# A decoder layer's first microseconds: warm-up data, order of loads, order of the first projections

**Profile.** One profiled execution on the slowest core, in us unless ns is written; L12 is line 12 of the kernel. 1 busy time (PEld: TensorE's weight loads), 2 busy tenths in 40 slices (PEclk: granted clock), 3 DMA queues, 4 the chain that ended last, 5 costly groups with the idle time before them and its releaser, 6 DMA issues.

```text
span 355.8 us, 5990 instructions; the slowest of 8 cores (354.8 to 355.8 us)
## 1 busy us (share of the span) xinstructions
PE 348.5 (98%) x2142; PEld 306.6 (86%) x2142; DVE 312.6 (88%) x634; ACT 201.1 (57%) x351; POOL 83.0 (23%) x57
## 2 busy tenths in 40 slices
PE   8999999999999999999999999999999999999996
PEld 8778788888888888887777689989999999999995
DVE  5898989889898788887799797999999999999973
ACT  3347566765576655754776746544555554455530
POOL 0053455423553224430568300000000000000000
PEclk9999999999999999999999999999999999999999
DMA  6997634446424465114101000101010101100001
GB/s 173 303 245 151 201 98 123 71 132 135 117 68 135 112 166 143 55 37 113 47 5 61 1 2 0 59 31 31 29 32 29 32 29 46 40 34 1 2 0 59
DMA packets 13853, 28.04 MB, mean 79 GB/s; under 512 B 1664, under 2 KB 4480, under 8 KB 13824
## 3 DMA queue, kind: packets, MB, share of 16 engines
q1 hardware_dynamic: 13824, 27.66, 28.6%
HBM read 27.13 MB, written 0.52 MB: 78 GB/s over the span
## 4 chain that ended last, share of the span: by engine, by line
PE 87%; DVE 6%; DMA 3%; issue 2%; SPq 1%; ACT 1%; DVEq 0%
PE bank L449 22%; PE bank L450 22%; PE bank L451 22%; PE bank L536 3%; DMA wv_raw<-wv_in 3%; PE bank L583 2%; PE bank L711 2%; PE bank L564 2%; PE bank L565 2%; PE bank L567 2%; DVE w_f L1189 1%; PE bank L599 1%; PE bank L588 1%; PE bank L578 1%; PE bank L579 1%
## 5 line engine op out<-in xcount | busy, mean ns | idle before, releaser
L802 ACT ACTIVATE w_hi<-w_f 128x1024 fp32r<-128x1024 f32 x48 | 50.9, 1061 | 42.9 <-DVE w_f L1189 41.9
L450 PE MATMUL bank<-xT,w_hi 128*128 128x256 f32 x240 | 67.5, 281 | 0.0
L449 PE MATMUL bank<-xT,w_hi 128*128 128x256 f32 x240 | 67.5, 281 | 0.0
L451 PE MATMUL bank<-xT,w_lo 128*128 128x256 f32 x240 | 67.4, 281 | 0.0
L404 POOL TENSOR_TENSOR wh_lo<-wqk_raw,wh_hi 128x1024 fp32r<-128x1024 f32 x15 | 36.0, 2402 | 109.0 <-ACT wh_hi L802 90.8
L1198 DVE TENSOR_TENSOR w_lo<-w_f,w_hi 128x1024 fp32r<-128x1024 f32 x46 | 54.6, 1213 | 0.5 <-ACT w_hi L802 0.5
L449 PEld LDWEIGHTS bank<-xT,w_hi 128*128 128x128 f32 x240 | 45.3, 189 | 0.5
L450 PEld LDWEIGHTS bank<-xT,w_hi 128*128 128x128 f32 x240 | 45.2, 188 | 0.5
L451 PEld LDWEIGHTS bank<-xT,w_lo 128*128 128x128 f32 x240 | 45.4, 189 | 0.0
L449 PE MATMUL bank<-xT,wh_hi 128*128 128x256 f32 (+1 forms) x132 | 44.1, 334 | 0.5 <-DVE wh_lo L1072 0.3
L451 PE MATMUL bank<-xT,wh_lo 128*128 128x256 f32 (+1 forms) x132 | 44.2, 335 | 0.0
(11 more groups left out here) (153 smaller groups left out, 808.9 us busy)
## 6 DMA issues: line engine op xcount, KB each, us to landing
wqk_raw<-wqk_in SPq DMA_DIRECT2D x16, 512.0 KB, 3.7
wv_raw<-wv_in SPq DMA_DIRECT2D x16, 256.0 KB, 6.5
wo_raw<-wo_in SPq DMA_DIRECT2D x16, 256.0 KB, 4.4
scales_gu<-scales_gu_in SPq DMA_DIRECT2D x16, 256.0 KB, 3.2
packed<-codes_in SPq DMA_DIRECT2D x15, 192.0 KB, 5.9
x<-x_in SPq DMA_DIRECT2D x2, 256.0 KB, 3.0
x_others<-x_in SPq DMA_DIRECT2D x2, 256.0 KB, 9.5
rope_t<-rope_in SPq DMA_DIRECT2D x1, 512.0 KB, 9.9
```

Source lines behind the costliest of these rows:

```text
L449: pe.matmul(dst, hi, rhi, start=first, stop=False)
L450: pe.matmul(dst, hi, rlo, start=False, stop=False)
L451: return pe.matmul(dst, lo, rhi, start=False, stop=last)
L802: act.activation(dst, src, ACT.Copy).then_inc(done, 1)
```

**Old kernel.**

| what | value |
|---|---|
| time, median of 3 runs | 357.87 us (357.86 to 357.88) |
| the profiled execution: its own time | 357.83 us |
| its span (slowest core) | 355.8 us (all cores 354.8 to 355.8) |
| PE busy | 348.5 us, 98% |
| DVE / ACT / POOL busy | 312.6 / 201.1 / 83.0 us |
| granted TensorE clock | 1.000 (0.999 on one core) |
| chain that ended last | PE 87%, DVE 6%, DMA 3%, issue 2% |

**Computes.**

```python
x = x + attn(layernorm(x), Wq, Wk, Wv, Wo)          # x: (4, 512, 512), 16 heads of 128, RoPE, causal
x = x + cross(layernorm(x), ctx_1024, Wq, bq, Wk, bk)
x = x + ffn(layernorm(x), gate, up, down)           # 4-bit weights, scales by 32, MLP 4096

def attn(x, Wq, Wk, Wv, Wo):
    q, k, v = split(x @ Wq), split(x @ Wk), split(x @ Wv)
    q, k = rope(q), rope(k)
    a = softmax(where(causal, -1e30, q @ k.T / sqrt(128)))
    return merge(a @ v) @ Wo

def layernorm(x):
    return (x - mean(x)) / sqrt(var(x) + 1e-5)
```

**Patch.**

- The warm-up matmuls read a tile of zeros that VectorE sets as its first instruction; before they read the identity that GpSimd builds. `FIRST_WAIT` goes from 9 to 6 filler matmuls.
- The first query and the first keys run as three rounds over the four chunks (hi by hi, hi by lo, lo by hi), each round behind its own wait; before, one wait for everything came first. The query's and the keys' weights are two loads.
- Others' tokens are asked for ahead of value weight pieces 2 and 3.
- The own values are made piece by piece, both tiles for each: pieces 0 and 1, the turning of tiles 2 and 3, piece 2, the rows of roots, piece 3.
- The inverse deviation of the first norm comes from ScalarE's Sqrt, a reciprocal and one Newton step; before, from a bit-pattern guess and Newton steps on VectorE alone. ScalarE gets Sqrt's table first and Exp's later. Others' means are taken ahead of the lo parts of pieces 2 and 3, their roots behind them.

```diff
-FIRST_WAIT = 9
+FIRST_WAIT = 6
@@ sync
-            head_weights(0)
-            for c in range(KC):
-                value_weights(0, c)
+            sp.dma_start(wqk_raw[:, 0, 0, :], wqk_in[0, :, 0, :]).then_inc(s_first_in, 16)
+            sp.dma_start(wqk_raw[:, 0, 1, :], wqk_in[0, :, 1, :]).then_inc(s_wqk[0], 16)
+            value_weights(0, 0)
+            value_weights(0, 1)
             tokens(2)
             tokens(3)
+            value_weights(0, 2)
+            value_weights(0, 3)
@@ tensor
+            def in_three_turns(dst, qk, tokens, x_parts, w_hi_done, w_lo_done):
+                parts = [(wh_hi[:, 0, qk, c * HD:(c + 1) * HD], wh_lo[:, 0, qk, c * HD:(c + 1) * HD],
+                          xT_hi[:, c, tokens], xT_lo[:, c, tokens]) for c in range(KC)]
+                pe.wait_ge(w_hi_done, 1)
+                pe.wait_ge(s_xt_hi, x_parts)
+                for c, (hi, lo, xhi, xlo) in enumerate(parts):
+                    pe.matmul(dst, hi, xhi, start=c == 0, stop=False)
+                pe.wait_ge(s_xt_lo, x_parts)
+                for c, (hi, lo, xhi, xlo) in enumerate(parts):
+                    pe.matmul(dst, hi, xlo, start=False, stop=False)
+                pe.wait_ge(w_lo_done, 1)
+                for c, (hi, lo, xhi, xlo) in enumerate(parts):
+                    last = pe.matmul(dst, lo, xhi, start=False, stop=c == KC - 1)
+                return last
...
+            pe.wait_ge(s_zeros, 1)
+            keep_clock(WARM_UP, SA_BANK, zeros)
             pe.wait_ge(s_const, 2)
-            keep_clock(WARM_UP, SA_BANK)
             transpose_x(0)
             transpose_x(1)
             keep_clock(FIRST_WAIT, O_BANK + 1)
             first_query()
             first_keys(False)
-            values(0, 0)
-            values(0, 1, range(1))
+            for c in range(2):
+                values(0, 0, range(c, c + 1))
+                values(0, 1, range(c, c + 1))
             transpose_x(2)
             transpose_x(3)
-            values(0, 1, range(1, KC))
+            for c in range(2, 3):
+                values(0, 0, range(c, c + 1))
+                values(0, 1, range(c, c + 1))
             rows_of_roots()
+            values(0, 0, range(3, KC))
+            values(0, 1, range(3, KC))
             first_keys(True)
@@ scalar
+            load_table(ACT.Sqrt)
+            deviations(range(QT), 1)
             hi_of_x(0)
             hi_of_x(1)
...
-            for c in range(KC):
+            for c in range(KC - 1):
                 hi_of_value_weights(0, c)
-            copy_values(0, 0)
+            deviations(range(QT, TT), 2)
+            hi_of_value_weights(0, KC - 1)
             hi_of_x(2)
             hi_of_x(3)
             hi_of_query_key_weights(1)
+            copy_values(0, 0)
+            copy_values(0, 1)
             hi_of_value_weights(1, 0)
             hi_of_value_weights(1, 1)
-            copy_values(0, 1)
+            load_table(ACT.Exp)
@@ vector
+            dve.memset(zeros, 0.0).then_inc(s_zeros, 1)
             own, others = range(QT), range(QT, TT)
-            means_of(own)
-            root_seed(own)
-            for factor in NEWTON[:-2]:
-                newton(own, factor)
+            means_of(own, 1)
+            roots(own, 1)
             lo_of_x(0)
             lo_of_x(1)
             lo_of_first_weights(0, s_first_hi, s_first_lo)
             lo_of_first_weights(1, s_wqk_hi, s_wqk_lo)
-            newton(own, NEWTON[-2], s_root)
+            roots_on_diagonal(own)
             lo_of_value_weights(0)
             lo_of_value_weights(1)
-            roots_on_diagonal(own)
+            means_of(others, 2)
             lo_of_value_weights(2)
             lo_of_value_weights(3)
-            means_of(others)
-            norm_root(others, s_root)
+            roots(others, 2)
             roots_on_diagonal(others)
             lo_of_x(2)
             lo_of_x(3)
```

More of the change, by code:

```diff
@@ L145, in decoder_layer @@
         ln_var, ln_rstd, ln_tmp = (place(n, [P, TT], F32) for n in ("ln_var", "ln_rstd", "ln_tmp"))
-        ln_std, scaled_eps = place("ln_std", [P, QT + 1], F32), place("scaled_eps", [P, 1], F32)
+        ln_std, scaled_eps = place("ln_std", [P, TT + 1], F32), place("scaled_eps", [P, 1], F32)
         sm_neg, sm_sum, sm_inv = (place(n, [P, QT], F32) for n in ("sm_neg", "sm_sum", "sm_inv"))
@@ L223, in decoder_layer @@
         xqk = place("xqk", [P, 2, S], F32)
+        zeros = swap[:, 0:P]
         ones, diagonal = prob[:, 0:P], prob[:, PB:P_LEN]
@@ L247, in decoder_layer @@
         s_wqk, s_wo, s_wv = [sem("s_wqk0"), sem("s_wqk1")], [sem("s_wo0"), sem("s_wo1")], [sem(f"s_wv{c}") for c in range(KC)]
-        s_const = sem("s_const")
+        s_const, s_zeros = sem("s_const"), sem("s_zeros")
         s_root, s_diag, s_rows, s_rope_t = sem("s_root"), sem("s_diag"), sem("s_rows"), sem("s_rope_t")
@@ L254, in decoder_layer @@
         s_ca = sem("s_ca")
+        s_first_in = sem("s_first_query_in")
         s_first_hi, s_first_lo = sem("s_first_query_hi"), sem("s_first_query_lo")
@@ L480, in values @@
                 for c in chunks:
-                    if g == t == 0:
+                    if g == 0 and t < QT:
                         pe.wait_ge(s_wv_lo, c + 1)
@@ L486, in values @@
                     last.then_inc(s_v, 1)
-            def first_query():
-                pe.wait_ge(s_first_lo, 1)
-                pe.wait_ge(s_xt_lo, QT)
-                for c in range(KC):
[L492 to L495, removed]
+            def in_three_turns(dst, qk, tokens, x_parts, w_hi_done, w_lo_done):
[12 more added lines that the diff above has]
+                return last
+            def first_query():
+                in_three_turns(bank[Q_BANK][:, 0:Q], 0, slice(0, Q), QT, s_first_hi, s_first_lo).then_inc(s_proj[0], 1)
             def first_keys(others):
-                pe.wait_ge(s_wqk_lo, 1)
-                pe.wait_ge(s_xt_lo, (QT, TT)[others])
                 tokens = slice(Q, S) if others else slice(0, Q)
[L501 to L504, removed]
+                last = in_three_turns(bank[K_BANK][:, tokens], 1, tokens, (QT, TT)[others], s_wqk_hi, s_wqk_lo)
                 if others:
@@ L616, in cross_transpose, with keep_clock @@
                 last.then_inc(s_ct, 1)
-            def keep_clock(count, dst):
+            def keep_clock(count, dst, src=ident[:, :]):
                 for _ in range(count):
-                    pe.matmul(bank[dst][:, 0:P], ident[:, :], ident[:, :], start=True, stop=True)
+                    pe.matmul(bank[dst][:, 0:P], src, src, start=True, stop=True)
+            pe.wait_ge(s_zeros, 1)
+            keep_clock(WARM_UP, SA_BANK, zeros)
             pe.wait_ge(s_const, 2)
-            keep_clock(WARM_UP, SA_BANK)
             transpose_x(0)
@@ L879, in cross_exponentials, with deviations, load_table @@
                                accum_out=cross_sum[:, t:t + 1]).then_inc(s_cexp, 1)
+            def deviations(tiles, count):
+                n = slice(tiles[0], tiles[-1] + 1)
+                act.wait_ge(s_var, count)
+                act.activation(ln_std[:, n], ln_mv[:, n, 1], ACT.Sqrt, bias=scaled_eps[:, :], scale=ROOT_SCALE).then_inc(s_std, 1)
+            def load_table(function):
+                act.wait_ge(s_const, 4)
+                act.activation(ln_std[:, TT:TT + 1], scaled_eps[:, :], function)
+            load_table(ACT.Sqrt)
+            deviations(range(QT), 1)
             hi_of_x(0)
             hi_of_x(1)
+            act.wait_ge(s_first_in, 16)
+            copy(wh_hi[:, 0, 0, :], wqk_raw[:, 0, 0, :], s_first_hi)
             act.wait_ge(s_wqk[0], 16)
-            copy(wh_hi[:, 0, 0, :], wqk_raw[:, 0, 0, :], s_first_hi)
             copy(wh_hi[:, 0, 1, :], wqk_raw[:, 0, 1, :], s_wqk_hi)
-            for c in range(KC):
+            for c in range(KC - 1):
                 hi_of_value_weights(0, c)
-            copy_values(0, 0)
+            deviations(range(QT, TT), 2)
+            hi_of_value_weights(0, KC - 1)
             hi_of_x(2)
@@ L948, in copy_turned_x @@
                 copy(xT_cross[:, :, n % 2 * P:(n % 2 + 1) * P], turned_x(n), s_xt_hi)
-            def deviation(t, count):
-                act.wait_ge(s_var, count)
-                act.activation(ln_std[:, t:t + 1], ln_mv[:, t, 1:2], ACT.Sqrt, bias=scaled_eps[:, :], scale=ROOT_SCALE).then_inc(s_std, 1)
             def less_its_mean(t):
@@ L963, in _ @@
             hi_of_last_context(0)
-            act.wait_ge(s_const, 4)
-            act.activation(ln_std[:, QT:QT + 1], scaled_eps[:, :], ACT.Sqrt)
+            load_table(ACT.Sqrt)
             act.wait_ge(s_pt, 2 * H)
@@ L969, in _ @@
             hi_of_last_context(1)
-            deviation(0, 1)
+            deviations(range(0, 1), 3)
             less_its_mean(0)
             copy_turned_x(TT + 1)
-            deviation(1, 2)
-            deviation(0, 3)
+            deviations(range(1, 2), 4)
+            deviations(range(0, 1), 5)
             less_its_mean(1)
@@ L978, in _ @@
```

(67 more changed lines are left out.)

**Forecast.** The start up to the first scores (28.27 us) was taken to bound: rows of roots near 18.5 us plus 9.4 us behind them put scores near 27.8, gaining 0.4 to 0.6 us, so 357.3 us, range 356.6 to 357.85.

**Outcome.** Change in run time: +0.45%.

The changed kernel took 358.98 and 359.80 us where the kernel before took 357.64 to 358.15 us: a ratio of 1.0045 (95% interval 1.0026 to 1.0064), so it is slower by 0.45%. The prediction was 357.3 us and faster. The profiled execution is the one of 358.98 us.

What follows compares the result with a forecast made beforehand.

Steps and rivals of the forecast that it cites:

- What the start gains reaches the end nearly whole: From the first head's scores, starting at 28.27 us before, TensorE hardly waits, so time gained earlier should survive to the end.
- The prediction's own condition for more: If others' tokens land a microsecond sooner than piece 3 did before, the gap ahead of the rows closes: 1.2 us gained.
- the gap ahead of the rows: TensorE idling just ahead of the rows of roots, expected to stay at about 0.8 us.
- the rows of roots start near 18.5: Before the scores: roots cost about 1.0 us instead of 2.1, so rows start 1.5 us sooner than 19.98.
- its terms, 8.3 and 1.4 less 0.2: Behind the rows: 8.3 us of work before, plus six piece 3 products of 1.4 us, less 0.2 us of TensorE idling.
- The prediction's way to a slower time: Pieces 2 and 3 land late, second group's weights are asked for 2 us later, VectorE stalls in head 0: 358.3 us.

**Why the prediction was wrong.**

It said 357.3 us, faster by 0.4 to 0.6 us; the kernel took 358.98 and 359.80 us, a ratio of 1.0045 (1.0026 to 1.0064). **The main cause is the order of the loads together with the orders of work that follow it.** The others' tokens are loaded ahead of value weight pieces 2 and 3, and their means are taken ahead of those pieces' lo parts (remainders); the own values are made piece by piece, with the last piece behind the rows of roots (the matmuls that spread the tokens' inverse deviations). Piece 3 then lands at 16.56 us on the slowest core instead of at 13.50, and TensorE, which had no gap between the first query and the scores on six of eight cores before (17.3 us), now needs 18.1 to 20.7 us for that stretch. With the three orders undone and all else of the change kept, the kernel was level with the one before (1.0007, 0.9991 to 1.0024); with the three orders alone put on the kernel before, it was slower by 0.92% (0.70 to 1.14). How the loss divides among the three orders is not shown: with the loads and the lo parts put back and TensorE's order kept, the one time is 359.94 us, though in the profile of another execution the last of the six cores at full clock starts its scores at 28.51 us instead of 29.59.

Point by point:

- *What the start gains reaches the end nearly whole.* Right, for a loss: from the first scores to the end both kernels need 327.5 to 327.6 us on every core.
- *The first query starts near 8.6 us, and this does not reach the scores by itself.* Right: it started at 8.10 to 9.55 us where it had been 9.65 to 10.54, and with the orders undone the average core gained 0.35 us at the scores and the slowest nothing.
- *The others' means end near 15.4 us, on tokens that land in the places of pieces 2 and 3.* The tokens came sooner than that: on the slowest core their moments start at 11.91 us and the means end at 14.4. The prediction's own condition for more, tokens a microsecond sooner, so that the gap ahead of the rows closes and 1.2 us are gained, was met in its first half; the gap was 1.57 us all the same, since it hangs on piece 3 and not on the tokens.
- *The two lo parts of weights are done near 16.8 us, so the rows of roots start near 18.5.* **This is the step that failed.** I gave the tokens new landing times and gave none to the pieces moved behind them. Piece 3 landed at 16.56 us, its lo part was done at 17.93 and the rows started at 19.36 on the slowest core, 0.9 us later than predicted and only 0.6 us earlier than before. The roots themselves cost 0.9 us there, about the 1.0 that was predicted.
- *Behind the rows stand 9.4 us of work, so the scores start near 27.8 and 0.4 to 0.6 us are gained.* The work was sized right: 9.55 us, from 19.36 to 28.91. The sum was rounded in its own favour: its terms, 8.3 and 1.4 less 0.2, give 9.5, and 18.5 and 9.5 give 28.0, a gain of 0.3 us.
- *The scores start when TensorE is through with that work* (assumed). Missed. The second group's value pieces wait for piece 3's lo part, and were asked for at 17.96 us instead of 14.91. ScalarE took two of them and a table load of 1.28 us ahead of the first query and keys, so the scores waited another 0.68 us, until 29.59. The prediction's way to a slower time named late pieces and late loads behind them (358.3 us) but put the stall on VectorE in the first head; it was ScalarE ahead of the first head. The Trainium skill, "TensorE: Matmul & The Clock Gate", section "Architectural detail: the array is 16× 32×32, not 1× 128×128", says that ScalarE and VectorE take their instructions strictly in order; the trace agrees, with ScalarE idle for 0.82 and 1.79 us on two loads while query and keys, behind them in its queue, were ready at 26.58 us and taken up at 27.91.
- *The slowest core's rows before stand for all cores after* (assumed). Missed. Two cores gained 0.9 us, more than forecast (scores at 26.34 and 26.66 us), while the slowest start moved from 28.27 to 29.59 us. ScalarE starts on piece 3 at 14.2 to 16.6 us, depending on the core.
- *An idle stretch costs its length* (assumed). Not so in the variants, though the profiled execution of the changed kernel itself kept its clock. In the other kernels built from this change or its orders, TensorE idled 1.8 us or more in one piece on twelve cores, and six of them ran at half clock, 1.2 GHz, afterwards: with query and keys put ahead of the second group on ScalarE, waits of 2.11 and 2.04 us were followed by a clock of 0.50 from about 20.0 to 23.5 us, which added 1.5 us and made those the slowest cores. The changed kernel's own execution of 359.80 us has two cores at 0.995, the mean clock that such a dip leaves; that they idled before it was not profiled, so there the link is argued. The Trainium skill, "TensorE: Matmul & The Clock Gate", section "Part 1: The HAM clock gate", says that the default state is throttled and activity releases the throttle; the rows agree in that the granted clock, 0.50 behind the idle stretch, was 1.00 again 3.4 us later with TensorE at work.

The waits stand one behind another, so curing one shows the next. With the six matmul products of piece 3 put ahead of the rows, the cores that ScalarE held started their scores as late as ever and the time stayed (1.0035, 1.0017 to 1.0054). With ScalarE freed (query and keys ahead of the second group), two more value pieces fell between scores and exponentials, 1.0 us was given back in the first head, and the time stayed too (1.0048, 1.0029 to 1.0067). With both edits, the last core at full clock started its scores at 27.70 us instead of 29.59, and lost 1.5 us in the first head (1.0050, 1.0027 to 1.0073).

Left open: why piece 3 becomes usable up to 2.4 us apart on different cores of one execution (from 10 to 15 us the DMA engines of the slowest core and of an early one were both busy throughout, yet the first moved 246 GB/s and the second 285), and why a wait of 2.51 us left one core's clock alone where 1.84 us halved another's.

**What to carry to other kernels.**

When a load is moved ahead of others, write down new landing times for those it overtakes, and follow them to everything that waits for their buffers: here the next group's loads and, through an in-order engine, work that needed none of them. Ask also whether the engine that sets the pace had a gap there at all: where it had none, a new order of its work alone cannot shorten the stretch and can open gaps in it. Read the start of every core, since the slowest decides and a change can help the average and hurt the metric. Count a stretch of two microseconds in which TensorE idles as more than its length, because half clock may follow.

**What the runs showed of the hardware.**

- After idling 1.84 to 2.41 us in one piece, TensorE was granted 0.50 of its clock for 3.4 us on 6 cores of the profiled executions of the experiments, beginning between 0.1 us before and 1.1 us after it was back at work. On 6 other cores 1.8 to 2.5 us of idling had no such effect, and shorter idling, up to 1.75 us, never had. One such dip lowers a core's mean clock over the run to 0.994 or 0.995 and costs 0.9 to 1.6 us.
- The same load, asked for at the same place in the queue on all cores, was taken up by ScalarE at 14.2 to 16.6 us from core to core; before, asked for 2.1 us sooner, at 12.2 to 13.5 us. ScalarE's start is a bound: the load may have landed a little sooner.
